# Expert dispatch batch by batch inside the second attention of a two-layer kernel

### What does this kernel compute?

```python
x = x + attention(layernorm(x), W_attn, b_attn, W_proj, b_proj)   # 16 heads, window 32
x = x + experts(layernorm(x), Ws, bs, Wg, Wu, Wd)

def experts(x, Ws, bs, Wg, Wu, Wd):            # D, F, E, K = 128, 344, 8, 2
    xt = x.reshape(-1, d)
    topk_w, topk_idx = jax.lax.top_k(xt @ Ws + bs, K)
    topk_w = jax.nn.softmax(topk_w, axis=-1)
    combine = sum(one_hot(topk_idx, E) * topk_w[..., None], axis=1)
    h = silu(einsum('td,edf->tef', xt, Wg)) * einsum('td,edf->tef', xt, Wu)
    return einsum('ted,te->td', einsum('tef,efd->ted', h, Wd), combine)
```

### Which lines change?

The dispatch leaves `gated_experts` and runs inside the second attention, two tiles (one batch) at a time, some three to six batches behind the attention's front. Its transposes and logits and ranks use the right half of `misc`. GpSimd takes the row deviations, the sums, the tags and the scatters; the loop has 13 more steps at its end. The removed rounds are in the kernel above; the core of what is added:

```diff
+        steps = range(-9 if dispatch is None else -10, UNITS + LEAD + (4 if dispatch is None else 17))
+        logit_cols = slice(SEQ, SEQ + HALVES * EX)
+        rank_cols = slice(SEQ + HALVES * EX, SEQ + 2 * HALVES * EX)
 # GpSimd, in its loop over steps
+                if s % 4 == 0 and dispatched(t - 6):
+                    carry(t - 6)                 # 2 adds
+                if s % 4 == 0 and dispatched(t - 4):
+                    row_deviations(t - 4)        # add, mult, pow, mult
                 if s % 4 == 0 and 0 <= t + 2 < BATCH:
                     normalise(t + 2)
+                if s % 4 == 1 and dispatched(t - 5):
+                    take(t - 5)                  # 1 add
+                if s % 4 == 1 and dispatched(t - 6):
+                    scatter(t - 6, 0)            # 2 indirect DMAs
+                if s % 4 == 2 and dispatched(t - 5):
+                    totals(t - 5)                # 1 add
+                if s % 4 == 2 and dispatched(t - 6):
+                    scatter(t - 6, 1)            # 2 indirect DMAs
+                if s % 4 == 3 and dispatched(t - 5):
+                    tag(t - 5)                   # 1 mult, 2 copies
                 if s % 4 == 3 and 0 <= t + 2 < BATCH:
                     split(t + 2)
+                if s % 4 == 3 and dispatched(t - 5):
+                    place_slots(t - 5)           # 1 mult
 # ScalarE
+            def turned_rows(d, w):
+                act.wait_ge(dp.turned, d + 1)
+                if has(w - 2):
+                    act.wait_ge(attn_ready, w - 1)
+                after(act, dp.logits_done, d)
+                act.activation(dp.xt[:, :], misc[:, SEQ:2 * SEQ], ACT.Copy).then_inc(dp.xt_ready, 1)
+                if s % 4 == 1 and dispatched(t - 4):
+                    normal_rows(t - 4)           # 2 activations
+                if s % 4 == 1 and dispatched(t - 5):
+                    gap_exp(t - 5)
+                if s % 4 == 2 and dispatched(t - 4):
+                    turned_rows(t - 4, w)
 # VectorE
+            def first_shares(d):
+                dve.wait_ge(dp.total_ready, d + 1)
+                after(dve, dp.tagged, d)
+                dve.reciprocal(dp.share[:, :, 0], dp.total[:, :]).then_inc(dp.first_ready, 1)
                 if has(w - 2):
                     output_rows(w - 2)
+                if s % 4 == 3 and dispatched(t - 4):
+                    expert_logits(t - 4)         # 1 add from PSUM
+                if s % 4 == 3 and dispatched(t - 5):
+                    rank_places(t - 5)           # 1 add from PSUM
                 if has(s):
                     maxima(s, 1)
+                if s % 4 == 0 and dispatched(t - 5):
+                    choose(t - 5)                # 2 max, gap, 2 max_index, copy, compare
+                if s % 4 == 0 and dispatched(t - 6):
+                    slots_of(t - 6)              # reduce, copy
...
-                if s % 4 == 3 and 0 <= t + 3 < BATCH:
+                if s % 4 == 2 and dp is not None and 0 <= t + 3 < BATCH:
                     moments_of(t + 3)
...
+                if s % 4 == 2 and dispatched(t - 5):
+                    first_shares(t - 5)
+                if s % 4 == 3 and dispatched(t - 3):
+                    row_moments(t - 3)           # 2 bn_stats, 2 bn_aggr
 # TensorE
             def small_products(s):
...
                     pe.wait_ge(attn_ready, w - 1)
+                if s % 4 == 2 and dispatched(t - 4):
+                    pe.wait_ge(dp.xt_ready, t - 3)
+                if s % 4 == 3 and dispatched(t - 4):
+                    pe.wait_ge(dp.logits_ready, t - 3)
+                if s % 4 == 3 and dispatched(t - 5):
+                    pe.wait_ge(dp.place_ready, t - 4)
...
                 misc_read(s - 1)
+                t = s // 4
+                if s % 4 == 2 and dispatched(t - 4):
+                    turn_rows(t - 4)             # 2 transposes
+                if s % 4 == 3 and dispatched(t - 4):
...
+                    expert_logits(t - 4)         # 2 matmuls of 8 columns
+                if s % 4 == 3 and dispatched(t - 5):
+                    rank(t - 5)                  # 3 matmuls of 16, 16 and 8 columns, bf16
                 if has(w - 2):
                     turn_output(w - 2)
 # gated_experts: the rounds go; what is left ahead of the experts
             def count():
-                pe.wait_ge(s["carried_ready"], ROUNDS)
-                pe.matmul(count_ps, ones[:, :], carried[:, :], start=True, stop=True).then_inc(s["counted"], 1)
+                pe.wait_ge(dispatch.carried_ready, BATCH)
+                pe.matmul(count_ps, dispatch.ones[:, :], dispatch.carried[:, :], start=True, stop=True).then_inc(s["counted"], 1)
```

More of the change, by code:

```diff
@@ L38, with __init__ @@
 LOCAL_WINDOW = 32
+EX, FX = 8, 344
+PARTS = -(-FX // P)
+SPAN = 2 * P
+REGION = BATCH * SEQ
+SLOT_TILES = 2 * REGION // SPAN + EX - 1
+SLOT_ROWS = EX * REGION + 8 * SPAN
+CARRIED = DIM + 2
+RETURN_AT, GATE_AT = DIM, DIM + 1
+EXPERT_COLS = PARTS * P
+RING = 8
+UNUSED = 1e6
+BLANK_LOADS = 8
+ROW_SETS = 3
+class Dispatch:
+    def __init__(self, sb, sem, w, experts, loaded, loads, slots, blanks, half_pow):
+        self.w, self.experts, self.loaded, self.loads = w, experts, loaded, loads
+        self.slots, self.blanks, self.half_pow = slots, blanks, half_pow
+        self.stats = sb("stats", [P, HALVES, 6])
+        self.moments = sb("moments", [P, HALVES, 2])
+        self.var_eps = sb("var_eps", [P, HALVES])
+        self.neg_mean = sb("neg_mean", [P, HALVES])
+        self.rstd = sb("rstd", [P, HALVES])
+        self.shift = sb("shift", [P, HALVES])
+        self.rows = [sb(f"rows{i}", [P, 2, HALVES, CARRIED]) for i in range(ROW_SETS)]
+        self.xt = sb("xt", [P, SEQ])
+        self.logits = sb("logits", [P, HALVES, EX])
+        self.top = sb("top", [P, HALVES, 8])
+        self.index = sb("index", [P, HALVES, 8], U32)
+        self.chosen = sb("chosen", [P, HALVES, 2])
+        self.gap = sb("gap", [P, HALVES])
+        self.gap_exp = sb("gap_exp", [P, HALVES])
+        self.total = sb("total", [P, HALVES])
+        self.share = sb("share", [P, HALVES, 2])
+        self.picked = sb("picked", [P, HALVES, 2, EX])
+        self.taken = sb("taken", [P, HALVES, EX], BF16)
+        self.carried = sb("carried", [P, EX], BF16)
+        self.place = sb("place", [P, HALVES, EX])
+        self.placed = sb("placed", [P, HALVES, 2, EX])
+        self.slot = sb("slot", [P, 2 * HALVES])
+        self.slot_index = sb("slot_index", [P, 2 * TILES], U32)
+        self.token_ids = sb("token_ids", [P, 2, TILES])
+        self.before = sb("before", [P, P], BF16)
+        self.ones = sb("ones", [P, P], BF16)
+        self.region_at = sb("region_at", [P, EX])
+        self.ids_in = sb("ids_in", [P, 2, TILES], I32)
+        self.order_in = self.xt[:, 0:P].bitcast(I32)
+        self.constants = sem("constants")
+        self.stats_ready = sem("stats_ready")
+        self.var_ready = sem("var_ready")
+        self.eps_added = sem("eps_added")
+        self.rstd_ready = sem("rstd_ready")
+        self.shift_ready = sem("shift_ready")
+        self.rows_ready = sem("rows_ready")
+        self.turned = sem("turned")
+        self.xt_ready = sem("xt_ready")
+        self.logits_done = sem("logits_done")
+        self.logits_ready = sem("logits_ready")
+        self.top_ready = sem("top_ready")
+        self.gap_ready = sem("gap_ready")
+        self.gap_exp_ready = sem("gap_exp_ready")
+        self.index_ready = sem("index_ready")
+        self.chosen_ready = sem("chosen_ready")
+        self.total_ready = sem("total_ready")
+        self.first_ready = sem("first_ready")
+        self.share_ready = sem("share_ready")
+        self.tagged = sem("tagged")
+        self.picked_ready = sem("picked_ready")
+        self.taken_ready = sem("taken_ready")
+        self.ranked = sem("ranked")
+        self.half_carried = sem("half_carried")
+        self.carried_ready = sem("carried_ready")
+        self.place_ready = sem("place_ready")
+        self.placed_ready = sem("placed_ready")
+        self.slot_ready = sem("slot_ready")
+        self.slots_ready = sem("slots_ready")
+        self.scattered = [sem(f"scattered{i}") for i in range(ROW_SETS)]
@@ L79, in batches, with attention @@
     return max(0, min(BATCH, n))
-def attention(nc, cfg, x_sb, weights, consts, loaded, loads, strip_rows, scratch, x_loaded=None, load_rest=None, load_some=None, clear_scratch=None):
+def attention(nc, cfg, x_sb, weights, consts, loaded, loads, strip_rows, scratch, x_loaded=None, load_rest=None, load_some=None, clear_scratch=None, dispatch=None):
     wq, wk, wv, wo, qk_bias, bias_rows, row_signs = weights
@@ L177, in attention @@
         x_added = sem("x_added")
-        steps = range(-9, UNITS + LEAD + 4)
+        steps = range(-9 if dispatch is None else -10, UNITS + LEAD + (4 if dispatch is None else 17))
+        dp = dispatch
         def s_heads(half):
@@ L205, in x_half, with dispatched @@
```

(194 more changed lines are left out.)

137 lines of the change are left out of this document (32 added, 105 removed).

### What does the profiler show before the change?

One profiled execution on the slowest core, in us unless ns is written; L12 is line 12 of the kernel. 1 busy time (PEld: TensorE's weight loads), 2 busy tenths in 40 slices (PEclk: granted clock), 3 DMA queues, 4 the chain that ended last, 5 costly groups with the idle time before them and its releaser, 6 DMA issues. The chain is left out here.

```text
span 1399.7 us, 29050 instructions
## 1 busy us (share of the span) xinstructions
PE 1130.0 (81%) x10121; PEld 842.9 (60%) x10121; DVE 782.1 (56%) x2254; ACT 658.9 (47%) x1396; POOL 517.5 (37%) x673
## 2 busy tenths in 40 slices
PE   3999999976899999847999689999997311199990
PEld 1555555535788888736888545555554211199990
DVE  3566666624677777635565436666653223077773
ACT  2466666545666666313343326555654211156550
POOL 3422233005655665224332132322310455545551
PEclk9999999987999999977999859999999555599996
DMA  4553344203555555419800142333320000222216
GB/s 147 194 168 135 110 138 148 85 2 114 193 185 198 196 174 186 148 61 343 250 1 1 23 158 108 130 113 132 108 108 2 21 32 31 66 65 70 77 53 189
DMA packets 96927, 163.31 MB, mean 117 GB/s; under 512 B 10616, under 2 KB 69184, under 8 KB 90320
## 3 DMA queue, kind: packets, MB, share of 16 engines
q1 hardware_dynamic: 86608, 141.60, 30.1%
q0 software_dynamic: 8672, 19.07, 4.6%
q10 hardware_dynamic: 1504, 0.79, 0.2%
HBM read 81.88 MB, written 79.00 MB: 115 GB/s over the span
## 5 line engine op out<-in xcount | busy, mean ns | idle before, releaser
L384 DVE TENSOR_REDUCE a_seg_max<-a_ring 128x6 f32<-128x768 f32 (+1 forms) x256 | 219.6, 858 | 142.4 <-PE a_ring L531 142.4
L328 ACT ACTIVATE a_probs<-a_ring 128x768 f32<-128x768 f32 (+1 forms) x256 | 183.6, 728 | 155.3 <-PE a_ring L541 155.3
L265 POOL TENSOR_TENSOR a_qk_rows<-a_qk,a_qk_rows 128x256 fp32r<-128x256 f32 x64 | 45.3, 729 | 319.9 <-ACT a_qk_rows L301 319.9
L531 PE MATMUL a_ring<-a_strips 31*128 31x256 f32 x1024 | 138.4, 348 | 5.4 <-DMA a_strips<-strip_scratch 5.4
L541 PE MATMUL a_ring<-a_strips 32*128 32x256 f32 x1024 | 130.0, 332 | 2.1 <-DMA a_strips<-a_neg_max_t 2.1
L561 PE MATMUL a_o_ps<-a_probs,a_v_aug 128*32 128x128 f32 (+2 forms) x2048 | 126.8, 319 | 0.9 <-ACT a_o_t L334 0.8
L531 PEld LDWEIGHTS a_ring<-a_strips 31*128 31x128 f32 x1024 | 82.2, 197 | 69.8 <-issue 62.1
L504 PE MATMUL a_ring<-a_mask_s,ident_bf 128*128 128x256 bf16 (+1 forms) x512 | 111.1, 301 | 1.0 <-ACT a_xt L290 1.0
L513 PE MATMUL a_ring<-a_mask_t,ident_bf 128*128 128x256 bf16 (+1 forms) x512 | 104.5, 287 | 8.7 <-DVE a_seg_max L384 8.1
L1897 POOL DMA_INDIRECT returned<-ffn_y_rows,ffn_back_index x78 | 74.6, 957 | 83.1 <-DVE ffn_y_rows L2084 70.9
L913 POOL DMA_INDIRECT moa_q_pick<-query_rows,moa_q_index x64 | 63.4, 990 | 78.7 <-issue 70.8
(11 more groups left out here) (336 smaller groups left out, 3004.7 us busy)
## 6 DMA issues: line engine op xcount, KB each, us to landing
a_strips<-strip_scratch SPq DMA_DIRECT2D x32, 1024.0 KB, 4.8
strip_scratch<-a_qk_rows SPq DMA_DIRECT2D x96, 256.0 KB, 2.8
slots<-blank SPq DMA_DIRECT2D x8, 2210.0 KB, 20.3
query_rows<-moa_q_rows SPq DMA_DIRECT2D x32, 512.0 KB, 2.9
moa_masks<-mask_scratch SPq DMA_DIRECT2D x16, 1024.0 KB, 5.4
moa_band_in<-band_scratch SPq DMA_DIRECT2D x32, 192.0 KB, 2.5
ffn_slot_in<-slots SPq DMA_DIRECT2D x39, 130.0 KB, 2.2
band_scratch<-moa_band SPq DMA_DIRECT2D x16, 256.0 KB, 3.2
```

The source lines that it names most:

```text
L328: act.activation(probs[u % 2][:, lo:lo + 2, :], ring[slot_of["t", u, half]][:, :, cfg.t_at:cfg.t_at + W], ACT.Exp, scale=scale).then_inc(p ...
L384: dve.tensor_reduce(seg_max[:, lo:lo + 2, u % GROUPS, :], src, mybir.AxisListType.X, ALU.max, negate=True).then_inc(s_reduced, 1)
L531: mm = pe.matmul(s_ps[:, j, (1 - late) * SEQ:(2 - late) * SEQ], rows[:, 0, late * P:(late + 1) * P], rows[:, 1, :], start=False, stop=(lat ...
```

### How long did it take before?

| | |
|---|---|
| median of 3 runs | 1400.09 us (1398.99 to 1400.33) |
| the profiled execution's own time | 1401.63 us |
| its span in the profile | 1399.7 us |
| TensorE busy, 900 to 940 us (second attention) | 39.23 of 40 us, granted clock 1.00 |
| VectorE, ScalarE, GpSimd busy in the same 40 us | 24.69, 23.89, 13.20 us |
| TensorE busy, 1105 to 1216 us (dispatch) | 12.96 of 111 us, granted clock 0.50 |
| TensorE busy, 1230 to 1340 us (experts) | 110.00 of 110 us, granted clock 1.00 |

### Did it help?

The kernel now needs 5.3% less time.

The changed kernel takes 1323.80 us (median of 4 runs, 1320.64 to 1330.45) against 1399.54 us before: a ratio of 0.9466, 95% interval 0.9447 to 0.9485, 75.7 us less. The profiled execution took 1320.64 us; its span is 1318.8 us. The profiled execution of the kernel before took 1401.63 us, so the two profiled executions lie 81.0 us apart, 5.3 more than the medians.

The account below looks back on a forecast made before the run. The attention was taken as bound by TensorE (busy 39.23 of 40 us), the dispatch as a serial chain with TensorE nearly idle. Sum: 1400 - 103 gained + 38 paid back = 1335 us, range 1308 to 1362.

Parts of the forecast that it names:

- 136 us of serial dispatch: Between attention and experts: the chain from first statistics to the experts' first transpose, TensorE nearly idle, 136 us, is taken off.
- a tail of 33 us: After the last x is added: late scatters, short operations, block change, count, tile list, last landing and slot load, 33 us.
- 38 us given back by the attention: In the attention: added TensorE work and stalls, together 2.7 us per batch over about 14 batches, cost 38 us.
- the 103 forecast: Dispatch between attention and experts: 136 us taken off and a 33 us tail left, so 103 us gained.
- The named part: Tail on GpSimd: twelve to sixteen late scatters, some 18 us, with about 5 us of short operations between them.
- The end of the block and the start of the experts: End of the tail: change of block, count and tile list, last landing and first slot load, near 10 us.
- The stall step: In the attention: late sums on GpSimd delay VectorE, which holds a ring slot against TensorE; all stalls 1.5 us per batch.
- the steps that choose experts overfill VectorE: In the attention: steps with `choose` overfill VectorE, counted within the 1.5 us of stalls per batch.
- TensorE's extra work: In the attention: two transposes, two logit products and three small rank products add some 1.2 us per batch of 15 us.

### Why was the prediction right on the gain and wrong on the stalls?

The prediction was 1335 us (1308 to 1362) from three terms: 136 us of serial dispatch taken off, a tail of 33 us left, 38 us given back by the attention. 1323.8 us came out.

- **That the gain is the overlap** is shown. Before, 139.3 us lay between the last addition to x and the experts' first transpose, TensorE nearly idle in them; in the changed kernel 43.2. With the same batch-by-batch dispatch put behind the attention, the kernel took 1410 us (one run), 10 more than before. The place is worth 86 us (1410 - 1324), the finer form by itself nothing. So the overlap is the main cause of the 75.7 us. The 136 us of the prediction begin 3.3 us behind the last addition to x, so the gain of this stage, 96.2 us, is 6.9 less than the 103 forecast, though the tail is 10 us longer.
- **The tail was put too low**, 33 us, and measured 43.2. The named part, the late scatters on GpSimd with short operations between, was put at 23 us and took 27.8, with 16 scatters. The end of the block and the start of the experts were put near 10 us and took 15.4, since one wait was not priced: at the end of the attention's block GpSimd's drain, the last instruction of its queue there, lasted until 5.3 us after the record of its last scatter. The landing of that scatter had been counted in the 10 us, and it came 4.0 us before the drain's end. With all scatters left out, the drain took 34 ns and the tail 23.9 us.
- **The stall step failed.** The prediction put 1.5 us of waiting per batch on TensorE: it said that GpSimd's scatters make the sums late, VectorE waits for them in its reciprocal, reaches its next maximum late and holds a PSUM slot against TensorE, and that the steps that choose experts overfill VectorE besides. The first half of it is in the trace (0.64 us of waiting a batch), the second is not: with the sums issued ahead of the scatters, and with all scatters left out, the period of a batch (from one addition to x to the next) stayed at 16.69 us against 16.68. With ScalarE's copy moved, as told next, the wait for the sums was still there and TensorE's idle time fell to 0.12 us a batch. VectorE takes the wait out of its slack, the time in which it would wait for TensorE anyway, and no overfilled step holds TensorE.
- **What TensorE did wait for** is ScalarE's copy of the turned rows (a batch's rows, which TensorE transposes for the logits) out of PSUM, queued behind an exponential whose scores were not there yet: 0.67 us a batch. With the copy moved ahead of that exponential, the period fell from 16.68 to 15.92 us and the time to 1312.5 us. Why TensorE must wait at all: its next transposes write the other half of the bank that ScalarE reads, and the program waits by bank. The Trainium skill, "PSUM — Partial Sum Buffer", section "PSUM bank collisions raise a hardware error", says to guard PSUM by bank and quadrant of partitions, as disjoint columns of one bank still collide. No run here shows a collision.
- **TensorE's extra work was put at twice its size**, 1.2 us a batch. Its busy time per batch rose from 15.19 to 15.82 us, by 0.62 (differences from unrounded values). In one batch of the trace the records of the added products add up to 1.4 us, but they overlap with their neighbours; from start to start they take 0.65 us. Its idle time per batch rose from 0.31 to 0.86, by 0.56. The two are the whole 1.18 us of longer period, where 2.7 had been forecast. The attention so paid 19.1 us, not 38: 11.8 in ten periods at full rate, 6.6 in the last four intervals, in which the attention runs out and the dispatch goes on, and the rest at its start.
- **3.9 us at the end were not foreseen.** The experts' first transpose to the end takes 177.9 instead of 181.8 us. 1.6 of them are the last block's semaphores, 45 to clear instead of 76 (2.6 instead of 4.2 us). The granted clock rose to 1.00 about 3 us sooner after the experts' first transpose than before; by the rows at either level that is worth half of it, some 1.4 us more, as an estimate. What the rest is isn't shown.

The size errors had opposite signs (the gain of the stage was put 7 us too high, the price in the attention 19 us too high, and 4 us at the end were left out), so that the time fell inside the range is in part luck: one mechanism in the sum was wrong. In the two profiled executions these errors come to 16 us; the medians lie 5.3 us closer together than those do, which leaves the 11 us between 1335 and 1323.8.

### What carries over to other kernels?

A serial stage moved into a stage with a busy engine costs that engine's extra work plus the waits in its own program order; read those from every place where the busy engine waits for a slower queue, and ask what stands ahead of the awaited instruction in that queue. A wait of another engine costs only what is left after its slack; here 0.64 us of VectorE's waiting cost nothing. Price added products by the distance from start to start, not by their records, where these overlap. Price the tail by the pace of the queue that drains last, and the end of a block by that queue's drain.

### What did the runs show of the hardware?

- GpSimd's drain at the end of the attention's block outlasted its scatters: it ended 5.3 us beyond the record of the last one and 4.0 us beyond its landing. It took 8.919 us in the changed kernel and in each of the three others that scatter there (dispatch put behind the attention, copy moved, sums first), and 34 ns with the scatters left out. What it waits for isn't shown: at the end of the first attention, which has no scatters, the changed kernel's GpSimd drain took 4.24 us and ended 2.8 us beyond the engine's last record, though its last DMA had been issued 30 us before.
- A scatter's record is 0.96 us, its landing 2.3 us after its start (median, in the tail). The Trainium skill, "Perfetto Trace Analysis", section "DMA Instruction — SWDGE (GPSIMD)", says that such a record ends when the descriptors are written and not when the data has moved; the trace agrees, as a landing is longer than the record.
- The granted clock falls while the attention runs out, at times that differ from kernel to kernel. In the changed kernel it was 1.00 until 1090 us, with TensorE busy 4.39 of the 5 us from 1075, and fell in the 5 us from 1090, with 2.37 busy. With the sums first it fell in the 5 us from 1075, with 4.01 busy, and was 0.50 from 1080; one batch interval there took 18.58 instead of 13.06 us. A difference of 5 us between such kernels can be this alone.
- At the experts' start the clock was 0.50 in both kernels. Before, it rose only in the window from 1225 to 1227 us, over 7 us after the first transpose; after, in 1144 to 1146, some 4 us after it.
